# Order of the opening and of heads 1 and 2 in a two-layer attention and experts kernel

### Which function is being tuned?

```
x  = hidden_states[core]                              # 512 x 256
xn = layernorm(x)
q, k, v, g = xn@Wq, xn@Wk, xn@Wv, xn@Wg               # 8 kv heads, 2 query heads each, width 128
a  = causal((q k^T / sqrt(128))^2 * exp(G_t - G_s))   # G = cumsum(log_sigmoid(6.906768 + g))
s  = concat_heads((a v) / (sum(a) + 1e-6)) @ Wc + bc
x  = x + s * silu(experts0(xn))                       # 32 routed (6 chosen) + 2 shared, relu^2
xn = layernorm(x)
s  = conv3(xn) + mixer(xn)                            # u, v, gates, cumulative sum over tokens
x  = x + s * silu(experts1(xn))                       # 16 routed (4 chosen) + 4 shared, silu * linear
```

### What does the change do?

GpSimd waits until all four token tiles are normalised before it makes the low parts of the first weights. The start has four more `keep_warm` products, and one fewer behind the last turned tile. The router is taken in two parts, with a tile of values between them. In heads 1 and 2 (`EARLY`) the first decay of the next head goes ahead of the Newton steps, the copy of the weighed values goes behind the first square, and TensorE adds the low parts of the weighing before it sums the high parts.

```diff
--- before.py
+++ after.py
@@ -46,7 +46,7 @@
 Y_SLOTS = 3 * REP
 MIX_G, MIX_V, MIX_U = range(3)
 CONSTS = 6
-WARM_UP, WARM_TURN = 11, (0, 2, 0, 3)
+WARM_UP, WARM_TURN = 15, (0, 2, 0, 2)
 AHEAD_W = 3
 
 COL_AT = {"bu": 0, "bv": 2, "bg1": 4, "bg2": 5, "conv0": 7, "conv1": 9, "conv2": 11, "conv_b": 13}
@@ -76,6 +76,7 @@
 SCRATCH = max(AT_FIX + T, MIX_XN + KC * T)
 
 TURN_AT = 6
+EARLY = (1, 2)
 
 BETWEEN = range(PIECE["e0", N0 - 1] + AHEAD_W + 1, PIECE["e1", AHEAD_W])
 
@@ -788,8 +789,9 @@
             keep_warm(WARM_UP, out_ps)
             turn_tokens(0, range(TT))
             values(0, [0])
-            router(0, rw0, LOG0, range(TT))
+            router(0, rw0, LOG0, (0, 1))
             values(0, [1])
+            router(0, rw0, LOG0, (2, 3))
             project(0, 0)
             project(0, 1)
             values(0, [2])
@@ -807,8 +809,12 @@
                     values(1, [1, 2])
                 else:
                     weigh_high(h - 1, 1)
-                    norm_high(h - 1, 1)
-                    weigh_low(h - 1, 1)
+                    if h in EARLY:
+                        weigh_low(h - 1, 1)
+                        norm_high(h - 1, 1)
+                    else:
+                        norm_high(h - 1, 1)
+                        weigh_low(h - 1, 1)
                     norm_low(h - 1, 1)
                 scores(h, 0, 2)
                 if last:
@@ -1045,9 +1051,11 @@
                 last = h == HKV - 1
                 if h and not last:
                     decays(h + 1)
-                if h:
+                if h and h not in EARLY:
                     y_high(h - 1, 0)
                 square(h, 0, 0)
+                if h in EARLY:
+                    y_high(h - 1, 0)
                 square(h, 0, 1)
                 if h == 0:
                     v_high(1, [1, 2])
@@ -1488,7 +1496,8 @@
             route0_logits()
             for h in range(HKV):
                 last = h == HKV - 1
-                apply_decay(h, 0, 0)
+                if h not in EARLY:
+                    apply_decay(h, 0, 0)
                 apply_decay(h, 0, 1)
                 if h > 2:
                     add_output((h - 1) // 2 - 1, (h - 1) % 2)
@@ -1518,10 +1527,12 @@
                 apply_decay(h, 1, 2)
                 if h:
                     y_low(h - 1, 1)
+                if not last:
+                    qk_low(h + 1, 2)
                 if h in ROUTE:
                     ROUTE[h]()
-                if not last:
-                    qk_low(h + 1, 2)
+                if h + 1 in EARLY:
+                    apply_decay(h + 1, 0, 0)
                 newton_a(h, 0)
                 newton_b(h, 0)
                 divide(h, 0)
@@ -1618,9 +1629,8 @@
                                channel_multiplier=1).then_inc(const_ready, 1)
             pool.affine_select(out=upto[:, :], in_=upto[:, :], compare_op=ALU.is_ge, fill=0.0, base=0, pattern=[[1, P]],
                                channel_multiplier=-1).then_inc(const_ready, 1)
-            split_lo(0)
-            split_lo(1)
-            for p in range(2, 6):
+            pool.wait_ge(tok_normed, TT)
+            for p in range(6):
                 split_lo(p)
             mask(0)
             for h in range(HKV):
```

### Where does the old version spend its time?

The page is one execution under the profiler, slowest core; times in us unless marked ns, Lnnn a source line. Parts: engine busy times, 40 slices in busy tenths (PEclk is TensorE's granted clock), DMA queues, the critical chain, the costliest instruction groups (busy, mean ns, idle before and its releaser), DMA issues.

```text
span 375.2 us, 5877 instructions; the slowest of 8 cores (369.0 to 375.2 us)
## 1 busy us (share of the span) xinstructions
PE 359.4 (96%) x2049; PEld 317.6 (85%) x2049; DVE 252.0 (67%) x464; ACT 238.5 (64%) x440; POOL 206.1 (55%) x187
## 2 busy tenths in 40 slices
PE   6899999999999999999999999999999899999993
PEld 6787888899999899999999888889998778888882
DVE  4466458697978878776865567776557679735434
ACT  3444988978786887747656566766758454545431
POOL 2531758466575737533866788883304385547521
PEclk9579999999999999999999999999999999999998
DMA  6331131212102010054666666655202275435101
GB/s 162 64 119 50 76 105 55 70 30 70 59 28 86 11 47 28 3 166 146 186 198 209 194 201 172 220 169 155 77 10 58 91 245 173 149 131 193 46 0 56
DMA packets 17676, 40.41 MB, mean 108 GB/s; under 512 B 2576, under 2 KB 3568, under 8 KB 17648
## 3 DMA queue, kind: packets, MB, share of 16 engines
q1 hardware_dynamic: 17648, 40.05, 34.1%
HBM read 39.40 MB, written 0.64 MB: 107 GB/s over the span
## 4 chain that ended last, share of the span: by engine, by line
PE 83%; DVE 6%; ACT 6%; issue 2%; DMA 1%; SPq 0%; POOL 0%; DVEq 0%; ACTq 0%
PE ring_ps L113 15%; PE ring_ps L114 14%; PE ring_ps L115 14%; PE acc_ps L113 7%; PE acc_ps L115 6%; PE acc_ps L114 6%; PE one_ps L113 3%; PE one_ps L115 2%; PE one_ps L114 2%; PE one_ps L601 2%; PE acc_ps L594 2%; PE acc_ps L577 2%; PE one_ps L585 2%; PE acc_ps L576 2%; DMA x<-in_x_tok 1%
## 5 line engine op out<-in xcount | busy, mean ns | idle before, releaser
L1566 POOL TENSOR_TENSOR w_lo<-w_raw,w_hi 128x512 fp32r<-128x512 f32 (+1 forms) x44 | 70.4, 1602 | 43.4 <-ACT w_hi L866 43.2
L113 PE MATMUL ring_ps<-xn_hi,w_hi 128*128 128x512 f32 (+1 forms) x184 | 72.6, 394 | 1.3 <-DVE scratch L1387 1.0
L1587 POOL TENSOR_TENSOR a_lo<-scratch,a_hi 128x512 fp32r<-128x512 f32 (+2 forms) x48 | 55.6, 1177 | 30.5 <-ACT scratch L925 30.5
L114 PE MATMUL ring_ps<-xn_lo,w_hi 128*128 128x512 f32 (+1 forms) x184 | 70.8, 385 | 0.0
L115 PE MATMUL ring_ps<-xn_hi,w_lo 128*128 128x512 f32 (+1 forms) x184 | 70.6, 383 | 0.0
L1598 POOL TENSOR_TENSOR scratch<-scratch 128x512 f32<-128x512 f32 x32 | 44.3, 1384 | 25.9 <-ACT scratch L956 25.8
L866 ACT ACTIVATE w_hi<-w_raw 128x512 fp32r<-128x512 f32 (+1 forms) x58 | 42.2, 729 | 2.0 <-PE acc_ps L115 1.6
L113 PEld LDWEIGHTS ring_ps<-xn_hi,w_hi 128*128 128x128 f32 x184 | 35.2, 191 | 7.4 <-DVE scratch L1387 1.6
L1333 DVE TENSOR_TENSOR ring_ps<-ring_ps,scratch 128x512 f32<-128x512 f32 (+2 forms) x48 | 28.2, 604 | 19.0 <-PE ring_ps L115 16.7
L115 PEld LDWEIGHTS ring_ps<-xn_hi,w_lo 128*128 128x128 f32 x184 | 34.9, 190 | 7.1
L114 PEld LDWEIGHTS ring_ps<-xn_lo,w_hi 128*128 128x128 f32 x184 | 35.1, 191 | 5.2 <-issue 0.2
(11 more groups left out here) (273 smaller groups left out, 982.6 us busy)
## 6 DMA issues: line engine op xcount, KB each, us to landing
w_raw<-in_w_e SPq DMA_DIRECT2D x34, 256.0 KB, 3.7
scratch<-gates SPq DMA_DIRECT2D x16, 512.0 KB, 4.6
w_raw<-in_w_e SPq DMA_DIRECT2D x20, 384.0 KB, 3.2
v_hi<-gates SPq DMA_DIRECT2D x8, 512.0 KB, 4.5
w_raw<-in_w_qk SPq DMA_DIRECT2D x8, 384.0 KB, 4.1
wc_raw<-in_w_c SPq DMA_DIRECT2D x8, 256.0 KB, 2.7
scratch<-g_rows SPq DMA_DIRECT2D x7, 256.0 KB, 3.5
w_raw<-in_w_v SPq DMA_DIRECT2D x4, 256.0 KB, 3.8
```

The source lines that it names most:

```text
L113: pe.matmul(out, w_hi, x_hi, start=first, stop=False)
L114: pe.matmul(out, w_hi, x_lo, start=False, stop=False)
L1566: pool.tensor_tensor(w_tile(w_lo, p), w_raw[:, p % RAW_SLOTS, 0:width], w_tile(w_hi, p).bitcast(F32), ALU.subtract).then_inc(w_lo_pool, 1)
L1587: pool.tensor_tensor(a_lo[:, at:at + width], att[:, at:at + width], a_hi[:, at:at + width].bitcast(F32), ALU.subtract).then_inc(a_ready, 1)
```

### What were the times without the change?

| what | value |
| --- | --- |
| time, 2 runs | 373.49 us median (373.34 to 373.63) |
| the profiled execution's own time | 376.96 us |
| its span (slowest core, core 6) | 375.2 us |
| spans of cores 0 to 7 | 372.0, 369.1, 373.6, 369.0, 370.5, 370.8, 375.2, 369.6 us |
| mean granted clock of cores 0 to 7 | 0.988, 0.999, 0.984, 0.999, 0.993, 0.993, 0.978, 0.994 |
| TensorE (matmul) busy | 359.4 us (96%) |
| VectorE, ScalarE, GpSimd busy | 252.0, 238.5, 206.1 us |
| chain of waits | TensorE 83%, VectorE 6%, ScalarE 6% |

### What was expected?

TensorE was taken to bound the kernel almost everywhere, busy 96% of the span, with gains only in the first 80 us. The sum was 373.5 - 1.2 (norm) - 2.0 (clock) - 0.5 (heads) = 369.8 us, range 367.5 to 372.5 us.

### Faster or slower?

The edit saved 0.66% of the run time.

| | before | after |
| --- | --- | --- |
| median of all runs | 374.70 us (28 runs, lowest 372.05) | 371.61 us (29 runs, lowest 370.36) |
| ratio | | 0.9934, interval 0.9916 to 0.9952 |
| the profiled execution's own time | 376.96 us | 371.40 us |
| spans of cores 0 to 7 | 369.0 to 375.2 us | 369.7, 368.4, 367.7, 369.2, 367.0, 367.6, 368.4, 368.6 us |
| mean granted clock of the cores | 0.978 to 0.999 | 0.994 to 0.999 |

The kernel is 0.7% faster, 2.5 us by the ratio (1.8 to 3.1 us). The forecast was 369.8 us, with a range of 367.5 to 372.5 us. One run of before and five of the changed kernel lie at 389 us or more, and the ratio is taken over the runs within 1.5% of each kernel's lowest. That cut also leaves out five of the seven runs of before that lie between 376.4 and 378.3 us, where the changed kernel has none: apart from its five long ones, all its runs lie at 374.2 us or less.

A forecast was written before the change was run, and what follows sets the result against it.

The forecast's parts named there:

- the norm: Opening: with GpSimd held back the last two tiles take 0.74 us, not 2.12; 1.0 to 1.4 us gained, 1.2 counted.
- the heads: Heads 1 and 2: the new order puts squares (0.7 us wait) and a Newton step (0.4 us) ahead of need; 0.5 us.
- The clock: Opening, 11 to 24 us: half speed costs core 6 about 6 us; earlier tiles and longer warm-up gain 2 us.
- the cores differ by this fall alone: Whole spans: cores without the half-speed stretch in the opening take 369.0 to 370.8 us, against 375.2 us.
- is ready about when TensorE asks for it: Opening: GpSimd's work begins near 9.9 us; its first low part, 1.27 us, is ready about when TensorE needs it.
- Past 85 us nothing moves: Everything after 85 us: TensorE hardly waits for the heads there, so no gain or loss was counted.
- The rival: Opening: GpSimd's late start idles TensorE, every core's clock falls until 24 us, about 376 us; no separate chance given.

### Why was the prediction right, and where it was not?

The prediction said 369.8 us, 1% less, with 367.5 to 372.5 us as its range; measured were 371.61 us and a ratio of 0.9934 (0.9916 to 0.9952). The time and the direction were right. Two of the three terms were mis-sized, the norm's and the heads', and a loss was missing from the sum. That the time came out in the range is in part luck: the heads gave 1.4 us more than counted, the norm less, and the experts took back up to 2.7 us. The starting value was low as well, 373.5 us from two runs where 28 runs have a median of 374.7 us.

**The main cause.** Two gains in two stretches, each there without the other. The new order of heads 1 and 2 takes 1.9 us out of the heads on every core (140.8 to 138.9 us from the sums of the gates to the last Newton step). Alone, with the old opening, it gave the same 138.9 us and a ratio of 0.9930 (0.9879 to 0.9982). The new opening brings all cores to the end of the opening at 22.9 to 24.1 us, where they came at 22.8 to 29.6 us. It does little for a core whose clock stood before, but it lifts those whose clock fell, and the slowest sets the time: alone it gave a ratio of 0.9942 (0.9907 to 0.9977). The two hardly add up in the time: 0.9930 times 0.9942 is 0.987, and the full change, at 0.9934, can't be told from the heads alone by its ratio. What the opening adds is seen in the spread: the kernel before has 7 of 28 runs between 376.4 and 378.3 us, most of which the ratio leaves out, the heads alone have 3 of 11 at 374.8 to 375.3 us with a core's clock at 0.980, and the full change has neither. A loss that stands against both is seen in the traces: the first experts take up to 2.7 us longer.

**The clock: right in what happens, not in what prevents it.** The prediction took the clock's fall (0.50 from 11 to 24 us on one core) as about 6 us; that core's opening ended 6.1 us behind that of an undisturbed one (29.6 against 23.5 us), so the price was right. It counted 2 us of it for the timed runs, and 3.2 us with the norm; the opening alone took off 2.2 us by its ratio (0.9 to 3.5 us), which leaves room for both. It said that the cores differ by this fall alone, which the rows don't bear out: core 5, counted among those without a fall (370.8 us), had a short one at 10 to 14 us, and core 4, without one, spanned 370.5 us, 1.5 us more than core 3, with its clock down between 270 and 278 us instead. It blamed GpSimd's low parts, which slow the norm and so starve TensorE, and trusted earlier tiles and longer warm-up together. GpSimd can't be the whole reason: on core 0 before, the clock was down (0.71 from 8 to 9 us) before GpSimd's first low part started at 9.13 us, in a gap of 2.75 us in which TensorE stood between its last warm-up product and the first turned tile; and cores 1 and 3, with the norm as slow (2.11 us) but their tokens earlier, kept 1.00. With GpSimd's wait taken back alone the norm was slow again (up to 2.62 us instead of 0.73), and all cores kept the full clock in the opening; none of them was late in that profile, and in one of ten runs a core's clock averaged 0.984. With the old warm-up put back alone, seven cores kept it, and the one whose tokens were normalised last fell although its norm took 0.73 us. So the longer warm-up does most of it, and neither part alone is shown to do all; the timed runs (0.9909 and 0.9876, with intervals of 0.8% and 2%) can't tell the two from the full change. The Trainium skill, "TensorE: Matmul & The Clock Gate", "What's actually happening", has the clock follow how busy the array has lately been. The traces agree in the fall (0.50 after the gaps around the turned tiles, 1.00 with four more warm-up products ahead of them); a half-speed start, which that section makes the default, they don't show, since the first 8 us stand at 1.00 on all cores.

**The norm: 1.2 us forecast, at most about 0.9 us found.** The step that failed is that, with GpSimd held back, its first low part "is ready about when TensorE asks for it". With the wait, TensorE stood 0.56 and 0.21 us for low parts. Cores with the slow norm ended the opening at 23.9 to 24.1 us without the wait, and most cores at 22.9 to 23.6 us with it; those whose norm was only a little disturbed (1.16 to 1.25 us) ended at 22.5 to 23.6 us without it, so they gained nothing. The mechanism of the slow norm is an exclusive one: without the wait, while GpSimd made two low parts in 2.54 us from 8.28 us on, two norm tiles of 0.37 us each came out 1.27 us apart, the length of one low part. That is the rule of the Trainium skill, "SBUF — State Buffer", "Who interferes with whom": a VectorE operation in a two-port mode and a GpSimd operation lock each other out for a whole instruction. By the same section an operation with one input in SBUF, outside those modes, is free of it; the traces agree, as the subtraction for `xn_lo`, which reads PSUM and SBUF, took 0.69 us beside GpSimd's work and without it.

**The heads: 0.5 us forecast, 1.9 us found.** The prediction added two waits of TensorE (0.7 us for squares, 0.4 us for a Newton step) and counted half of the sum. The halving had no row behind it, and the list was short: TensorE also waited 0.5 us for the last low part of head 2's projections, which the change moves ahead of the router's work on VectorE. Taken whole, these waits are 1.7 us (0.42, 0.42, 0.53 and 0.30 us on core 3 before), and on the same core none of them is left after, so they make up most of the 1.9 us. In each of the heads 1 and 2 the first square was held up by two things in a row: the decay behind the Newton steps and the division on VectorE, and the copy behind the division on ScalarE. Freed of both, the square starts right behind the decays' exponentials, 1.1 us sooner in head 1 (23.5 instead of 24.7 us behind the sums of the gates), and about as much in head 2. With only the copy put back in front of the square, the heads took 140.7 to 141.0 us again, and TensorE waited 1.9 us for squares. So the early decay and TensorE's own new order are together worth almost nothing without moving the copy behind. Neither of them was tried alone, and the copy moved behind was not tried without them.

**"Past 85 us nothing moves" failed.** The last Newton step to the first SiLU took 90.1 us on every core before, and 90.1 to 92.8 us after, because weight loads landed in 3.7 to 5.1 us (median of a core) instead of 3.2 to 4.0 us. With most of the gates' loads cut short the stretch was back at 90.2 us on six of eight cores, and the kernel took 370.3 us (ratio 0.9824, 0.9761 to 0.9887, from four runs); so it is a matter of the loads, not of the engines' order. What made the traffic worse is most likely that the cores now run in step. In seven profiles, with the cores paired 0 and 1, 2 and 3, and so on, cores whose neighbour was 1.6 us or more away all took 90.1 or 90.2 us; of the 40 whose neighbour was within 1.0 us, 35 took longer than that. In 25 timed runs of the changed kernel the spans of such neighbours also vary together (correlations 0.46 to 0.66), those of other cores on average not (0.01). These are correlations: no kernel put cores apart on purpose, so it isn't shown. The Trainium skill, "HBM Reference", "Specifications (TRN2)", says that the cores of a pair share the memory's bandwidth. It would fit that the neighbour counts and nearness to other cores does not (four cores of different pairs ended the heads within 0.7 us of each other before, each at 90.1 us); that these numbers are those pairs is assumed.

**The rival** (TensorE starved by GpSimd's late start, the clock down on all cores, about 376 us) did not come: the wait for the low parts is real, but 0.8 us long in all, and the clock stayed at 1.00.

Left open: the router in two parts was not tried alone, and it isn't known why some of the cores that run in step lose 0.1 us and others 4.3 us.

### What carries over to other kernels?

When pricing a reorder by the waits of the bottleneck engine, take the whole list in that stretch and halve nothing without a reason: here 1.7 us of waits stood for a gain of 1.9 us. Then follow the held-up instruction back on each engine that it passes: a chain that crosses two in-order engines must be opened on both, and with only ScalarE's part put back 1.8 of the 1.9 us were gone. A fix that makes all cores equally fast may also make them load at the same time; compare stretches core by core, and look at the median time to landing before and after. And when one thing is held back for another, look at who asks for it next: here the wait for the norm was gone, and half of it was back as a wait for the low parts.

### What did the runs show of the hardware that was not expected?

- Whether a core's clock falls in the opening goes with small differences in when its tokens are ready: with one and the same program, cores whose norm's last tiles began 0.4 us apart (8.77 and 9.17 us) kept 1.00 or fell to 0.50. With the longer warm-up and GpSimd's wait a core that began them at 9.40 us kept 1.00. The fall lasted from about 3.5 us (old warm-up, core 7) to over 13 us (before, core 6).
- A load of 64 KB of gates broadcast to all partitions took 3.4 to 5.7 us to landing (medians of the eight cores), where one of 512 KB took 4.4 to 6.8 us: an eighth of the bytes saved little of its own time (the packets under 512 bytes rose from 753 to 786 per core to 4094 to 4121 between 160 and 250 us), but the 256 KB weight loads beside it landed in 3.1 to 4.2 us instead of 3.7 to 5.1 us.
